# Routed-attention kernel: the stages of all five queues in another order within their slots

## The chip, the cores and the metric

The kernel runs on one core of a Trainium2 chip. The core has five engines that take their instructions strictly in the order of their own queue and wait for each other only by semaphores: TensorE (PE), VectorE (DVE), ScalarE (ACT), GpSimd (POOL) and SyncE (SP, which here only starts transfers). The metric is the time of one execution in microseconds (us), median of several runs.

## The reference, cut to what matters

```
mod = silu(c) @ wmod                       # six rows of 128 for each of 16 batches
h = layernorm(x) * (1 + ca) + sa           # x is 16 x 256 x 128
x = x + ga * causal_attention(h, W, b)     # one head of 128            -> phase A
h = layernorm(x) * (1 + cb) + sb
light = local_attention(rmsnorm(h))        # 2 windows of 128, 8 heads  -> phase L
s_q, idx_q = route(h, q_token, 128)        # 50 sequential iterations, then
s_kv, idx_kv = route(h, kv_token, 256)     # the top 128 of 256 rows    -> selection (T)
heavy = attention(rows idx_q over all rows, 8 heads)                  # -> phase H
x = x + gb * (light + scatter(heavy * s_q, idx_q))
```

## The kernel before, in words

Each batch goes through three phases, A, L and H, and each phase is cut into some dozens of small stages, every one belonging to one engine. Time is cut into slots. On each engine a list gives for every stage a phase, a lag and a function, and `run_slots` walks through the slots and, within a slot, through the list: a stage is issued for batch b when the slot is the batch's first slot plus the lag. Phase A starts a batch every two and a half slots; L starts one every four slots from slot 14, H one every four slots from slot 78, so that H follows L without a gap. Entries marked T are asked in every slot and do the selection (slots 49 to 76 or so), some weight preparation, and the first gather. The lists do nothing but fix the order of each queue: what really sets a start is the order together with the semaphores. A lag that changes by four therefore moves a stage past one whole batch of its neighbours.

The heavy stage of batch b, in the order of its data: GpSimd gathers the 128 chosen rows with an indirect DMA (`gather`, L416), PE transposes them (`row_transpose`, L830), projects queries (`project_q`, L839) and keys, and multiplies them (`scores_h`, L872) into four units u of two heads each. For each unit DVE takes the negated maximum (`neg_max_h`, L1281), ACT the exponentials with their sums (`exps_h`, L613), DVE the reciprocal (`recip_h`, L1287), POOL the scaling (`normalise_h`, L411, tile pr0 to pr3), PE the transpose (`p_transpose_h`, L883, all four units through the one PSUM bank 4), and ACT its copy (`pt_evac_h`, L623). DVE also moves the projected values out of PSUM (`v_evac_h`, L1275) and the attention's output (`o_evac_h`, L1294). Then come `values_h` (L898), `out_heavy` (L910), `finish_heavy` on DVE (L1300), and `scatter` (L434), an indirect DMA from POOL that adds 128 rows to the output.

The light stage has the same chain with four units of four heads: `neg_max` (L1136), `exps` (L570), `recip` (L1142), `normalise` (L399), `p_transpose` (L794). `select_1`, `select_2` and `select_3` put the iterations of the routing (L1182) and the rounds of the top-128 search (L1204 to L1208) between DVE's stages.

```
for t in range(END):
    for phase, lag, f, *unit in stages:
        ...
            b, rest = divmod(t - lag - (L0 if phase == "L" else H0), 4)
            if rest == 0 and 0 <= b < B:
                f(b, *unit)
```

Of the kernel before, what the change touches and what calls it, by code (L numbers as in the profile page):

```python
# [46 lines left out]
def run_slots(stages):  # L47

    for t in range(END):
        for phase, lag, f, *unit in stages:  # L50
            if phase == "A":
                if t - lag in A_AT:
                    f(A_AT.index(t - lag))
            elif phase == "T":
                f(t)
            else:
# [5 lines that stand above are left out]
def adaln_routed_attention(nc, x, w_attn, b_attn, gamma_l, wq_l, wkv_l, wo_l, q_tok, kv_tok,  # L62
                           gamma_h, wq_h, wkv_h, wo_h, c, wmod, out):
    with ExitStack() as ctx:
# [204 lines left out]
        def emptied(use, b):  # L269

            order = sorted((A_AT[i] + lag, n, u, i) for i in range(B) for n, (u, lag) in enumerate(A_LAGS.items())
                           if a_bank(u, i) == a_bank(use, b))
            n = [(u, i) for _, _, u, i in order].index((use, b))
            return evacuation(*order[n - 1][2:]) if n else (None, 0)
# [45 lines left out]
        def _(pool):  # L320
# [109 lines left out]
            def scatter(b):  # L430
                pool.wait_ge(hv["fin"], b + 1)
                if b == 0:
# [1 line left out]
                pool.indirect_dma_start(out_rows, bass.IndirectOffsetOnAxis(rows_at[:, b:b + 1], 0), rt[b % 2][:, :], None,  # L434
                                        compute_op=ALU.add).then_inc(hv[f"out{b % 2}"], 16)

            run_slots([("L", 5, normalise, 1), ("A", 12, xhat), ("L", 13, add_light), ("A", 8, ln2_rstd),
                       ("T", 0, gather_first), ("H", 9, normalise_h, 3), ("L", 4, normalise, 0), ("A", 11, rms),
                       ("A", 7, residual), ("H", 6, normalise_h, 0), ("H", 6, normalise_h, 1), ("H", 6, normalise_h, 2),
                       ("H", 1, gather), ("L", 6, normalise, 3), ("H", 19, scatter), ("L", 5, normalise, 2),  # L440
                       ("A", 9, modulate)])


        @block.scalar
        def _(act):
# [171 lines left out]
            def pt_evac_h(b, u):  # L617
                g = 4 * b + u
                act.wait_ge(hv["PTp"], g + 1)
                if g == 0:  # L620
# [1 line left out]
                at_least(act, hv["Op"], b)  # L622
                act.activation(pt[u][:, :], ps[4][:, :], ACT.Copy).then_inc(hv["PT"], 1)  # L623

            run_slots([("A", 6, pt_evac_a), ("H", 8, pt_evac_h, 3), ("H", 3, k_evac_h), ("L", 7, pt_evac_act, 2),
                       ("A", 5, exps_a), ("T", 0, cd_act), ("H", 6, exps_h, 3), ("L", 6, pt_evac_act, 1),
                       ("A", 2, h_evac), ("L", 5, exps, 2), ("L", 3, k_evac_l), ("H", 5, exps_h, 1), ("L", 2, q_evac_l),
                       ("L", 4, exps, 0), ("H", 6, pt_evac_h, 0), ("A", 13, xt_hi), ("H", 5, exps_h, 2),
                       ("A", 3, qk_evac), ("H", 1, xq_evac), ("L", 7, pt_evac_act, 3), ("L", 4, exps, 1),
                       ("L", 6, exps, 3), ("A", 10, squares), ("L", 5, pt_evac_act, 0), ("A", 1, ln1),  # L630
                       ("H", 2, q_evac_h), ("L", 9, o_evac), ("H", 7, pt_evac_h, 2), ("H", 4, exps_h, 0), ("A", 9, ln2),
                       ("H", 6, pt_evac_h, 1), ("L", 4, v_evac_l)])


        @block.tensor
        def _(pe):
# [267 lines left out]
            def out_heavy(b):  # L904
# [4 lines left out]
                for q in range(4):  # L909
                    mm = pe.matmul(ps[5][:, 0:D], oT[b % 2][:, q, :], wo_h_sb[:, q, :], start=(q == 0), stop=(q == 3))  # L910
                mm.then_inc(hv["outp"], 1)

            run_slots([("H", 12, out_heavy), ("L", 2, project_q_l), ("L", 9, values), ("L", 8, p_transpose, 3),
                       ("A", 6, p_transpose_a), ("L", 4, scores), ("H", 8, p_transpose_h, 3), ("A", 4, scores_a),
                       ("L", 5, project_v), ("T", 0, heavy_piece), ("H", 1, row_transpose), ("H", 7, p_transpose_h, 1),
                       ("L", 7, p_transpose, 2), ("H", 2, project_q), ("L", 5, p_transpose, 0), ("H", 5, project_vh),
                       ("L", 6, p_transpose, 1), ("T", 0, selection), ("H", 3, project_kh_0), ("L", 3, project_k_l),
                       ("A", 2, h_transpose), ("H", 4, scores_h), ("A", 3, query_key), ("H", 8, values_h),
                       ("H", 3, project_kh_1), ("H", 7, p_transpose_h, 2), ("A", 13, x_transpose), ("A", 7, values_a),
                       ("L", 10, out_light), ("H", 5, p_transpose_h, 0), ("A", 4, value_a)])  # L920


        @block.vector
        def _(dve):
# [371 lines left out]
            def finish_heavy(b):  # L1296
# [3 lines left out]
                dve.scalar_tensor_tensor(rt[k][:, :], ps[5][:, 0:D], selT[:, 2, b:b + 1], mod_bc[:, b, 3, :],  # L1300
                                         ALU.mult, ALU.mult).then_inc(hv["fin"], 1)

            run_slots([("H", 4, k_evac_h), ("T", 0, late_mean), ("H", 5, recip_h, 0), ("H", 4, neg_max_h, 0),
                       ("H", 5, neg_max_h, 3), ("L", 6, neg_max, 3), ("H", 6, recip_h, 1), ("L", 9, o_evac_l),
                       ("A", 5, neg_max_a), ("T", 0, select_1), ("L", 4, neg_max, 0), ("L", 5, recip, 1),
                       ("A", 11, route), ("H", 4, neg_max_h, 1), ("A", 5, v_evac), ("L", 7, recip, 3),
                       ("A", 8, ln2_stats), ("L", 2, q_evac_l), ("L", 4, neg_max, 1), ("H", 7, recip_h, 3),
                       ("A", 8, aggregate), ("A", 4, mask_max), ("A", 11, norm_squares), ("L", 5, v_evac_l),
                       ("H", 12, finish_heavy), ("H", 6, recip_h, 2), ("L", 7, pt_evac, 2), ("A", 9, neg_mean_rstd2),
                       ("T", 0, select_2), ("H", 4, neg_max_h, 2), ("T", 0, weights), ("L", 3, k_evac_l),  # L1310
                       ("A", 11, keep_scores), ("A", 7, attn_out), ("H", 6, v_evac_h), ("A", 8, var_eps),
                       ("L", 5, pt_evac, 0), ("H", 10, o_evac_h), ("L", 5, recip, 2), ("T", 0, select_3),
                       ("A", 13, xt_lo), ("L", 6, pt_evac, 1), ("L", 4, recip, 0), ("L", 7, pt_evac, 3),
                       ("A", 5, recip_a), ("L", 11, finish_light), ("L", 4, neg_max, 2)])


_INS = ["L0_attn_x", "L0_attn_W", "L0_attn_b", "L0_ffn_gamma_light", "L0_ffn_wq_light", "L0_ffn_wkv_light",
# [20 lines left out]
```

## Time and profile before

| | |
|---|---|
| runs | 501.89, 500.12, 501.69 us; median 501.69 |
| the profiled execution | 501.88 us, span 500.1 us |
| mean granted TensorE clock | 0.986 of 2.4 GHz |
| busy share of the span | PE 90%, DVE 69%, ACT 69%, POOL 53% |

The span runs from the first to the last recorded instruction; what lies around it is 1.8 us. Phase A fills the first 50 us alone, A and L overlap up to about 200 us, L and the selection share 200 to 310 us, and from 331 us on only H runs. A busy share over the whole span mixes these stages, so the stages are read apart.

### The profile page before, as it was taken

What the parts mean: (1) busy time and instruction counts of PE and PEld (TensorE: products, weight loads), DVE (VectorE), ACT (ScalarE), POOL (GpSimd) and SP (SyncE); (2) the same over time, 40 slices, a digit from 0 to 9 for tenths busy, and PEclk for the clock granted to TensorE, in tenths of its full rate; (3) what the DMA queues carried; (4) which work ended last, traced back from release to release, by engine and by line L of the source; (5) the groups of instructions that cost most, each with busy time, mean ns of one, the idle gap of its engine ahead of it and who ended that gap; (6) DMA issues with size and microseconds to landing.
All of it is one profiled execution on the core that took longest, in us unless ns stands there. A gap on an engine that the chain in (4) does not pass through costs nothing.

```text
span 500.1 us, 11927 instructions
## 1 busy us (share of the span) xinstructions
PE 447.7 (90%) x4021; PEld 390.7 (78%) x4021; DVE 346.6 (69%) x1130; ACT 346.5 (69%) x1260; POOL 263.8 (53%) x297
## 2 busy tenths in 40 slices
PE   3676888999899989988997989999999999999994
PEld 1464777888898977877886977889888889888883
DVE  6767788778788998789779984545546564556551
ACT  2268898778798868857776757767666777667761
POOL 7316566375566676331333334554555666655655
PEclk9999999999999999989999889999999999999998
DMA  8860000000001010000000000100010000110002
GB/s 223 252 263 23 13 11 12 12 23 23 12 22 32 5 32 23 22 12 2 12 13 10 12 2 18 33 17 7 11 18 13 12 12 11 17 18 11 7 7 21
DMA packets 18107, 16.26 MB, mean 33 GB/s; under 512 B 1952, under 2 KB 16816, under 8 KB 17792
## 3 DMA queue, kind: packets, MB, share of 16 engines
q1 hardware_dynamic: 14048, 11.70, 7.4%
q0 software_dynamic: 3248, 3.41, 4.2%
q8 instruction: 32, 0.52, 0.4%
q10 hardware_dynamic: 752, 0.40, 0.3%
q14 instruction: 27, 0.22, 0.2%
HBM read 10.23 MB, written 5.28 MB: 31 GB/s over the span
## 4 chain that ended last, share of the span: by engine, by line
PE 49%; DVE 11%; POOL 4%; issue 4%; ACT 3%; POOLq 0%; ACTq 0%; DVEq 0%
PE bank L872 6%; PE bank L883 5%; PE bank L898 5%; PE bank L780 4%; PE bank L639 4%; PE bank L641 4%; PE bank L640 4%; PE bank L810 4%; PE bank L839 3%; PE bank L910 3%; DVE cd_min L1182 2%; ACT pr L570 2%; PE bank L794 2%; POOL pr L399 2%; PE bank L821 2%
## 5 line engine op out<-in xcount | busy, mean ns | idle before, releaser
L399 POOL TENSOR_TENSOR pr<-pr,rinv 128x512 f32<-128x512 f32 x64 | 66.8, 1044 | 100.6 <-DVE rinv L1142 100.3
L411 POOL TENSOR_TENSOR pr<-pr,rinv 128x512 f32<-128x512 f32 x64 | 72.8, 1158 | 63.5 <-DVE rinv L1287 63.5
L570 ACT ACTIVATE pr<-bank,nmx 128x128 f32<-128x128 f32 x256 | 90.5, 378 | 20.1 <-DVE nmx L1136 20.1
L613 ACT ACTIVATE pr<-bank,nmx 128x256 f32<-128x256 f32 x128 | 59.5, 488 | 19.3 <-DVE nmx L1281 19.3
L1281 DVE TENSOR_REDUCE nmx<-bank 128x2 f32<-128x512 f32 x64 | 41.9, 682 | 35.0 <-PE bank L872 35.0
L623 ACT ACTIVATE pt<-bank 128x512 f32<-128x512 f32 x64 | 38.2, 597 | 27.5 <-PE bank L883 27.5
L570 ACT ACTIVATION_READ_ACCUMULATOR pr<-bank,nmx 128x1 f32 x256 | 55.8, 218 | 0.0
L794 PE MATMUL bank<-ident,pr 128*128 128x128 f32 x256 | 39.2, 275 | 11.6 <-POOL pr L399 9.8
L1136 DVE TENSOR_REDUCE nmx<-bank 128x4 f32<-128x512 f32 x64 | 42.3, 673 | 6.8 <-PE bank L780 6.6
L794 PEld LDWEIGHTS bank<-ident,pr 128*128 128x128 f32 x256 | 29.5, 140 | 17.8 <-POOL pr L399 12.4
L883 PE MATMUL bank<-ident,pr 128*128 128x128 f32 x256 | 38.9, 274 | 2.3 <-ACT pt L623 2.3
L780 PE MATMUL bank<-KT,QT 64*128 64x128 f32 x512 | 36.7, 299 | 0.6 <-DVE KT L1113 0.2
L780 PEld LDWEIGHTS bank<-KT,QT 64*128 64x128 f32 x512 | 33.7, 207 | 3.5 <-issue 3.3
L582 ACT ACTIVATE pt<-bank 128x512 f32<-128x512 f32 x35 | 21.2, 606 | 19.6 <-PE bank L794 19.6
L883 PEld LDWEIGHTS bank<-ident,pr 128*128 128x128 f32 x256 | 29.3, 140 | 5.9 <-POOL pr L411 2.0
L810 PE MATMUL bank<-pt,V 128*64 128x128 f32 x512 | 32.3, 280 | 0.0
L872 PE MATMUL bank<-KT,QT 64*128 64x256 f32 x256 | 32.0, 389 | 0.0
L898 PEld LDWEIGHTS bank<-pt,V 128*64 128x64 f32 x512 | 27.6, 137 | 5.1 <-issue 5.1
L898 PE MATMUL bank<-pt,V 128*64 128x128 f32 x512 | 31.5, 276 | 0.0
L821 PE MATMUL bank<-wo_l_sb,oT 128*128 128x128 f32 x256 | 31.3, 275 | 0.0
L1267 DVE COPY KT<-bank 128x512 f32<-128x512 f32 x16 | 11.1, 692 | 28.6 <-PE bank L641 28.6
L810 PEld LDWEIGHTS bank<-pt,V 128*64 128x64 f32 x512 | 28.5, 140 | 2.5 <-issue 1.3
(222 smaller groups left out, 1318.7 us busy)
## 6 DMA issues: line engine op xcount, KB each, us to landing
mod_bc<-mod_rows_scratch SPq DMA_DIRECT2D x1, 3072.0 KB, 11.5
X<-in_L_attn_x SPq DMA_DIRECT2D x4, 512.0 KB, 9.0
xh_scratch<-xhs SPq DMA_DIRECT2D x16, 128.0 KB, 1.8
out<-X SPq DMA_DIRECT2D x16, 128.0 KB, 1.8
mod_bc<-mod_rows_scratch SPq DMA_DIRECT2D x1, 1024.0 KB, 4.5
wkv_raw<-in_L_ffn_wkv_light SPq DMA_DIRECT2D x1, 512.0 KB, 10.7
wmod_sb<-in_L_wmod ACTq DMA_DIRECT2D x1, 384.0 KB, 5.4
wq_raw<-in_L_ffn_wq_heavy POOLq DMA_DIRECT2D x1, 256.0 KB, 7.1
```

The source lines that it names most:

```text
L399: pool.tensor_tensor(q, q, rinv[u][:, :, None].broadcast_to([P, 4, P]), ALU.mult)\
L411: pool.tensor_tensor(q, q, rinv[u][:, 0:2, None].broadcast_to([P, 2, N]), ALU.mult)\
L570: act.activation(pr[u][:, i * P:(i + 1) * P], ps[bank][:, i * P:(i + 1) * P], ACT.Exp, bias=nmx[u][:, i:i + 1], accum_out=sums[u][:, i:i + ...
L613: act.activation(pr[u][:, i * N:(i + 1) * N], ps[bank][:, i * N:(i + 1) * N], ACT.Exp, bias=nmx[u][:, i:i + 1], accum_out=sums[u][:, i:i + ...
L780: mm = pe.matmul(ps[SCORE_BANKS[w][i]][:, c * P:(c + 1) * P], QT[b % 2][rows, c, t], KT[b % 2][rows, c, t], start=True, stop=True)
L794: mm = pe.transpose(ps[4][:, i * P:(i + 1) * P], pr[u][:, i * P:(i + 1) * P], ident[:, :])
L810: mm = pe.matmul(ps[VALUE_BANKS[w]][i * DH:(i + 1) * DH, q * P:(q + 1) * P], V[b % 2][:, w, h * DH:(h + 1) * DH], pt[2 * w + i][:, q * P:( ...
L872: mm = pe.matmul(ps[SCORE_BANKS[n][i]][:, m * N:(m + 1) * N], QT[b % 2][rows, c, 0:NQ], KT[b % 2][rows, c, :], start=True, stop=True)
L883: mm = pe.transpose(ps[4][:, i * P:(i + 1) * P], pr[u][:, i * P:(i + 1) * P], ident[:, :])
L898: mm = pe.matmul(ps[6][i * DH:(i + 1) * DH, c * NQ:(c + 1) * NQ], V[b % 2][:, w, h * DH:(h + 1) * DH], pt[2 * n + i][:, (2 * m + w) * P:(2 ...
L1136: dve.tensor_reduce(nmx[u][:, :], ps[SCORE_BANKS[u // 2][u % 2]][:, :].rearrange("p (h t) -> p h t", h=4), AX.X, ALU.max, negate=True).the ...
L1281: dve.tensor_reduce(nmx[u][:, 0:2], ps[SCORE_BANKS[u // 2][u % 2]][:, :].rearrange("p (h t) -> p h t", h=2), AX.X, ALU.max, negate=True).t ...
```

## The change

No function is touched: the four lists of `run_slots` for POOL, ACT, PE and DVE are replaced by lists with the same entries in another order and with other lags. The list of SP stays. Of the diff two lines of POOL's list are shown; the rest has the same form:

```
-                       ("H", 1, gather), ("L", 6, normalise, 3), ("H", 19, scatter), ("L", 5, normalise, 2),
...
+                       ("L", 5, normalise, 2), ("H", 12, scatter), ("T", 0, gather_first), ("H", 5, normalise_h, 3),
```

In the queues themselves most of the heavy and light stages keep their neighbours: many lags and list positions change together so that the same cyclic order comes out. Three places where it does not are shown.

The first is POOL's queue in the middle of the heavy phase. L411 is `normalise_h` (pr0 to pr3 are the four units of a batch), L434 the scatter, L416 the gather. Before, one batch reads:

```order
L411 TENSOR_TENSOR pr0<-pr0,rinv0 128x512
L411 TENSOR_TENSOR pr1<-pr1,rinv1 128x512
L411 TENSOR_TENSOR pr2<-pr2,rinv2 128x512
L434 DMA out<-rt0,rows_at 4096x128
L411 TENSOR_TENSOR pr3<-pr3,rinv3 128x512
L416 DMA xg0<-xh_scratch,rows_at 128x128
```

and in the changed kernel:

```order
L411 TENSOR_TENSOR pr0<-pr0,rinv0 128x512
L411 TENSOR_TENSOR pr1<-pr1,rinv1 128x512
L434 DMA out<-rt0,rows_at 4096x128
L416 DMA xg0<-xh_scratch,rows_at 128x128
L411 TENSOR_TENSOR pr2<-pr2,rinv2 128x512
L411 TENSOR_TENSOR pr3<-pr3,rinv3 128x512
```

The scatter has moved ahead of unit 2, and the gather from behind unit 3 to the place right behind the scatter. The scatter is that of batch b-2 where it was that of batch b-3, b being the batch whose units are scaled. The pair of scatter and gather stands so in twelve batches (2 to 13); batches 0 and 1 have no scatter yet, and 14 and 15 no gather any more.

The second place is DVE's queue over the same batch (nmx are the maxima, rinv the reciprocals, V and oT the copies out of PSUM, rt the finished heavy rows). Before:

```order
L1281 TENSOR_REDUCE nmx0<-bank0 128x2
L1281 TENSOR_REDUCE nmx1<-bank7 128x2
L1300 SCALAR_TENSOR_TENSOR rt0<-bank5,selT,mod_bc 128x128
L1281 TENSOR_REDUCE nmx2<-bank2 128x2
L1287 RECIPROCAL rinv0<-sums0 128x2
L1281 TENSOR_REDUCE nmx3<-bank3 128x2
L1287 RECIPROCAL rinv1<-sums1 128x2
L1287 RECIPROCAL rinv2<-sums2 128x2
L1275 TENSOR_SCALAR V0<-bank0,selT 128x512
L1275 TENSOR_SCALAR V0<-bank7,selT 128x512
L1294 COPY oT1<-bank6 128x512
L1287 RECIPROCAL rinv3<-sums3 128x2
```

and in the changed kernel:

```order
L1281 TENSOR_REDUCE nmx0<-bank0 128x2
L1281 TENSOR_REDUCE nmx1<-bank7 128x2
L1287 RECIPROCAL rinv0<-sums0 128x2
L1281 TENSOR_REDUCE nmx2<-bank2 128x2
L1300 SCALAR_TENSOR_TENSOR rt0<-bank5,selT,mod_bc 128x128
L1287 RECIPROCAL rinv1<-sums1 128x2
L1281 TENSOR_REDUCE nmx3<-bank3 128x2
L1275 TENSOR_SCALAR V0<-bank0,selT 128x512
L1275 TENSOR_SCALAR V0<-bank7,selT 128x512
L1287 RECIPROCAL rinv2<-sums2 128x2
L1294 COPY oT1<-bank6 128x512
L1287 RECIPROCAL rinv3<-sums3 128x2
```

The reciprocal of unit 0 has moved ahead of the third maximum, and the reciprocal of unit 2 behind the two copies of V. On PE the only stage of the heavy cycle that moves is `row_transpose` (L830), from behind `values_h` to the place between the transpose of unit 2 and `out_heavy`. On ACT the copy of the keys moves behind the copy of unit 2, and that of the gathered rows ahead of the exponentials.

The third place is DVE's queue in the light phase while the top-128 search runs (L1204, L1207 and L1208 are one round; QT and KT are copies of projected queries and keys). Before, from the fourth maximum of a batch on:

```order
L1136 TENSOR_REDUCE nmx<-bank 128x4
L1204 MAX top_all<-left 32x8
L1207 MATCH_REPLACE left<-top_all,left 32x256
L1208 MAX_INDEX top_at<-top_all,left 32x8
L1113 COPY QT<-bank 128x512
...
L1142 RECIPROCAL rinv<-sums 128x4
L1204 MAX top_all<-left 32x8
L1207 MATCH_REPLACE left<-top_all,left 32x256
L1208 MAX_INDEX top_at<-top_all,left 32x8
L1113 COPY KT<-bank 128x512
```

where "..." are two more rounds, and in the changed kernel:

```order
L1136 TENSOR_REDUCE nmx<-bank 128x4
L1113 COPY QT<-bank 128x512
L1204 MAX top_all<-left 32x8
L1207 MATCH_REPLACE left<-top_all,left 32x256
L1208 MAX_INDEX top_at<-top_all,left 32x8
...
L1142 RECIPROCAL rinv<-sums 128x4
L1113 COPY KT<-bank 128x512
```

with two more rounds at "..." too. The copies have moved ahead of a round each; between the maximum and the reciprocal of the same unit stand the same three rounds and one copy as before.

## Rows read from the trace of the kernel before

**Rows 1.** Stretch, length, busy PE, PEld, DVE, ACT, POOL, clock, DMA share, GB/s.
```profile
40.00:200.00 160.00, 145.68 (x1306) 129.03 (x1305) 132.41 (x507) 130.89 (x523) 98.92 (x129) 1.00 0.06 19
200.00:318.00 118.00, 105.46 (x1013) 93.33 (x1011) 92.60 (x301) 81.72 (x329) 41.70 (x44) 0.96 0.04 13
331.00:469.00 138.00, 138.00 (x1287) 121.77 (x1285) 75.39 (x168) 96.26 (x299) 83.10 (x75) 1.00 0.09 13
```

**Rows 2.** Chain that ended last over one heavy batch: start, length, piece.
```profile
416.40 1.93 PE bank L872 x16
...
420.23 0.26 PE bank L830
...
426.53 0.51 PE bank L883 x4
427.05 1.06 PE bank L872 x7
```

**Rows 3.** Timeline of the same batch, POOL: start, length, instruction, idle before it.
```profile
419.81 3.04 POOL L411 TENSOR_TENSOR pr<-pr,rinv 128x512 f32<-128x512 f32 x3 [3.59 <-DVE rinv L1287]
423.01 1.60 POOL L434 DMA_INDIRECT out<-rt,rows_at  x1 [0.15 <-issue]
424.07 1.62 POOL L411 TENSOR_TENSOR pr<-pr,rinv 128x512 f32<-128x512 f32 x1
425.86 1.00 POOL L416 DMA_INDIRECT xg<-xh_scratch,rows_at  x1 [0.16 <-issue]
```

**Rows 4.** Timeline of the same batch, ACT, DVE and PE's weight loads.
```profile
419.06 0.20 ACT L613 ACTIVATION_READ_ACCUMULATOR pr<-bank,nmx 128x1 f32 x1
...
419.57 0.16 DVE L1287 RECIPROCAL rinv<-sums 128x2 f32<-128x2 f32 x1
...
420.86 0.23 ACT L613 ACTIVATION_READ_ACCUMULATOR pr<-bank,nmx 128x1 f32 x1
...
421.12 0.17 DVE L1287 RECIPROCAL rinv<-sums 128x2 f32<-128x2 f32 x1 [0.73 <-ACT pr L613]
421.30 1.41 DVE L1275 TENSOR_SCALAR V<-bank,selT 128x512 f32<-128x512 f32 x2
...
422.62 0.68 DVE L1294 COPY oT<-bank 128x512 f32<-128x512 f32 x1
...
424.94 0.46 PEld L883 LDWEIGHTS bank<-ident,pr 128*128 128x128 f32 x4
...
425.37 0.97 PEld L910 LDWEIGHTS bank<-wo_h_sb,oT 128*128 128x128 f32 x8
```

**Rows 5.** Timeline of the last batch and the last scatters.
```profile
483.68 3.04 POOL L411 TENSOR_TENSOR pr<-pr,rinv 128x512 f32<-128x512 f32 x3 [4.78 <-DVE rinv L1287]
...
486.88 0.42 PEld L883 LDWEIGHTS bank<-ident,pr 128*128 128x128 f32 x4 [0.99 <-POOL pr L411]
...
491.57 1.57 POOL L434 DMA_INDIRECT out<-rt,rows_at  x1 [0.30 <-issue]
```

**Rows 6.** Tile xg: transfers of the gather, from issue to landing.
```profile
DMA to landing us min/median/max: 2.5/2.6/4.1
```

**Rows 7.** Timeline where L passes into H, POOL and PE.
```profile
304.78 1.10 POOL L416 DMA_INDIRECT xg<-xh_scratch,rows_at  x1 [0.16 <-issue]
...
307.28 1.97 PE L810 MATMUL bank<-pt,V 128*64 128x128 f32 x32
...
312.30 0.99 POOL L416 DMA_INDIRECT xg<-xh_scratch,rows_at  x1
313.31 1.05 POOL L399 TENSOR_TENSOR pr<-pr,rinv 128x512 f32<-128x512 f32 x1
```

**Rows 8.** Timeline of one light batch during the top-128 search, PE and DVE.
```profile
270.01 0.39 PE L639 MATMUL bank<-XT_hi,K_w_lo 128*128 128x256 f32 x1 [0.79 <-DVE QT L1113]
...
272.36 0.14 DVE L1142 RECIPROCAL rinv<-sums 128x4 f32<-128x4 f32 x1
...
273.68 0.66 PE L794 MATMUL bank<-ident,pr 128*128 128x128 f32 x4 [2.69 <-POOL pr L399]
```

More of the change, by code:

```diff
@@ L435, in scatter @@
                                         compute_op=ALU.add).then_inc(hv[f"out{b % 2}"], 16)
-            run_slots([("L", 5, normalise, 1), ("A", 12, xhat), ("L", 13, add_light), ("A", 8, ln2_rstd),
-                       ("T", 0, gather_first), ("H", 9, normalise_h, 3), ("L", 4, normalise, 0), ("A", 11, rms),
-                       ("A", 7, residual), ("H", 6, normalise_h, 0), ("H", 6, normalise_h, 1), ("H", 6, normalise_h, 2),
-                       ("H", 1, gather), ("L", 6, normalise, 3), ("H", 19, scatter), ("L", 5, normalise, 2),
-                       ("A", 9, modulate)])
+            run_slots([("H", 1, gather), ("A", 10, modulate), ("L", 12, add_light), ("A", 11, rms),
+                       ("H", 5, normalise_h, 2), ("H", 4, normalise_h, 1), ("A", 7, residual), ("L", 4, normalise, 0),
+                       ("A", 8, ln2_rstd), ("L", 6, normalise, 3), ("A", 11, xhat), ("H", 2, normalise_h, 0),
+                       ("L", 5, normalise, 2), ("H", 12, scatter), ("T", 0, gather_first), ("H", 5, normalise_h, 3),
+                       ("L", 4, normalise, 1)])
         @block.scalar
@@ L623, in pt_evac_h @@
                 act.activation(pt[u][:, :], ps[4][:, :], ACT.Copy).then_inc(hv["PT"], 1)
[L625 to L632, printed above, removed]
+            run_slots([("H", 6, pt_evac_h, 0), ("A", 6, pt_evac_a), ("H", 4, k_evac_h), ("H", 5, exps_h, 3),
+                       ("A", 2, h_evac), ("L", 2, q_evac_l), ("L", 8, pt_evac_act, 3), ("L", 7, pt_evac_act, 2),
+                       ("L", 3, k_evac_l), ("L", 4, exps, 0), ("L", 5, exps, 2), ("T", 0, cd_act), ("A", 13, xt_hi),
+                       ("A", 3, qk_evac), ("L", 5, pt_evac_act, 0), ("H", 8, pt_evac_h, 3), ("L", 4, exps, 1),
+                       ("A", 1, ln1), ("L", 6, pt_evac_act, 1), ("L", 6, exps, 3), ("L", 9, o_evac), ("H", 2, q_evac_h),
+                       ("H", 7, pt_evac_h, 1), ("A", 9, ln2), ("H", 0, xq_evac), ("H", 4, exps_h, 0),
+                       ("H", 4, exps_h, 1), ("H", 4, exps_h, 2), ("A", 4, exps_a), ("H", 7, pt_evac_h, 2),
+                       ("A", 10, squares), ("L", 4, v_evac_l)])
         @block.tensor
@@ L911, in out_heavy @@
                 mm.then_inc(hv["outp"], 1)
[L913 to L920, printed above, removed]
+            run_slots([("H", 7, p_transpose_h, 1), ("A", 6, p_transpose_a), ("H", 3, project_kh_0), ("L", 4, scores),
+                       ("A", 4, scores_a), ("H", 5, project_vh), ("H", 5, p_transpose_h, 0), ("L", 5, project_v),
+                       ("H", 8, p_transpose_h, 2), ("L", 5, p_transpose, 0), ("L", 7, p_transpose, 2),
+                       ("H", 0, row_transpose), ("H", 2, project_q), ("H", 3, project_kh_1), ("L", 3, project_k_l),
+                       ("L", 6, p_transpose, 1), ("H", 12, out_heavy), ("A", 2, h_transpose), ("A", 3, query_key),
+                       ("A", 13, x_transpose), ("A", 7, values_a), ("H", 8, p_transpose_h, 3), ("H", 4, scores_h),
+                       ("A", 4, value_a), ("L", 8, values), ("T", 0, selection), ("L", 7, p_transpose, 3),
+                       ("T", 0, heavy_piece), ("L", 10, out_light), ("H", 8, values_h), ("L", 1, project_q_l)])
         @block.vector
@@ L1301, in finish_heavy @@
                                          ALU.mult, ALU.mult).then_inc(hv["fin"], 1)
[L1303 to L1314, printed above, removed]
@@ new lines, in _ @@
+            run_slots([("H", 7, neg_max_h, 3), ("L", 5, recip, 0), ("A", 5, v_evac), ("H", 5, neg_max_h, 2),
+                       ("H", 4, k_evac_h), ("L", 5, neg_max, 2), ("L", 6, neg_max, 3), ("L", 9, o_evac_l),
+                       ("H", 7, v_evac_h), ("L", 2, q_evac_l), ("T", 0, select_1), ("L", 12, finish_light),
+                       ("L", 8, pt_evac, 3), ("L", 4, neg_max, 0), ("A", 11, route), ("H", 4, neg_max_h, 0),
+                       ("L", 4, neg_max, 1), ("A", 4, mask_max), ("H", 4, neg_max_h, 1), ("L", 5, recip, 1),
+                       ("L", 7, recip, 3), ("T", 0, weights), ("A", 8, ln2_stats), ("A", 8, aggregate),
+                       ("L", 5, v_evac_l), ("H", 13, finish_heavy), ("L", 7, pt_evac, 2), ("A", 11, norm_squares),
+                       ("H", 7, recip_h, 2), ("H", 11, o_evac_h), ("L", 3, k_evac_l), ("A", 11, keep_scores),
+                       ("T", 0, late_mean), ("A", 8, var_eps), ("T", 0, select_2), ("L", 5, pt_evac, 0),
+                       ("A", 7, attn_out), ("A", 4, neg_max_a), ("T", 0, select_3), ("A", 9, neg_mean_rstd2),
+                       ("H", 7, recip_h, 3), ("A", 5, recip_a), ("L", 5, recip, 2), ("A", 13, xt_lo),
+                       ("L", 6, pt_evac, 1), ("H", 4, recip_h, 0), ("H", 6, recip_h, 1)])
```

## The prediction

> **What bounds the kernel now.** Read first the busy time by stretch [rows 1]: the reader is to see that the stages differ. From 331 to 469 us, where only the heavy phase runs, PE is busy for all of 138.00 us; between 40 and 200 us it is idle for 160.00 - 145.68 = 14.3 us, and between 200 and 318 us for 118.00 - 105.46 = 12.5 us, there at a mean clock of 0.96. Then read the chain that ended last over one heavy batch [rows 2]: from `scores_h` at 416.40 to the next `scores_h` at 427.05, 10.65 us, it is PE from end to end. So in the heavy phase nothing can be won by order, and whatever makes PE wait there is added in full, once per batch. Whether it comes to that is a question of slack, and that is read from the timeline of the same batch [rows 3, 4].
>
> **The change in the heavy phase, step by step.** Times are those of the batch whose `scores_h` starts at 416.40.
>
> The transpose of unit 2 starts with its weight load at 424.94 [rows 4]. It needs unit 2 from POOL. Before, POOL scales units 0, 1 and 2 in one stretch from 419.81 to 422.85 (3.04 us, 1.01 each) [rows 3]. How long PE takes to see that is shown where it does wait: in the last batch POOL ends such a stretch at 483.68 + 3.04 = 486.72 and the weight load that it releases starts at 486.88, 0.16 later [rows 5]. The slack of unit 2 is thus 424.94 - 422.85 - 0.16 = 1.93 us.
>
> In the changed kernel scatter and gather stand between units 1 and 2.
>
> 1. Start of unit 0. Its reciprocal moves ahead of the third maximum. It then starts when the exponentials are done: their last row ends at 419.06 + 0.20 = 419.26, and DVE follows such an end by 421.12 - (420.86 + 0.23) = 0.03 [rows 4]. So 419.29 instead of 419.57, and POOL starts at 419.81 - 0.28 = 419.53.
> 2. Units 0 and 1: 2 x 1.01, to 421.56. The reciprocal of unit 1 comes later than before, after one maximum and the finished rows, but still before unit 0 is done.
> 3. Scatter: 0.15 of issue and 1.60 [rows 3], from 421.71 to 423.31. Its rows come from `finish_heavy` of batch b-2, which DVE has done before the reciprocal of unit 1; so no wait.
> 4. Gather: 0.16 of issue and 1.00 [rows 3], from 423.47 to 424.47. Two DMAs issued one after the other do not stand in this trace without a wait beside them; the 0.30 ahead of the second last scatter is the nearest row [rows 5], which is 0.14 more.
> 5. Unit 2. Its reciprocal now stands behind both copies of V; they end at 421.30 + 1.41 = 422.71 and the reciprocal with them, long before 424.47. What a scaling takes behind an indirect DMA: behind the scatter it ended at 424.07 + 1.62 = 425.69, which is 1.08 after the scatter's end [rows 3]; behind a gather it took 0.02 and 1.05 [rows 7]. So unit 2 ends at 425.55, and the transpose's weight load starts at 425.71: 0.77 us later than before.
> 6. Behind that transpose PE now also has `row_transpose`. Its 0.26 of the chain [rows 2] was spent ahead of the values' projection, and is now spent behind the wait; ahead of the wait the time saved buys nothing. It overlaps its neighbours in part, so 0 to 0.26; I take 0.13.
>
> Unit 3 (426.6 on POOL) is needed by PE only behind `row_transpose` and `out_heavy`, whose load alone started 0.43 after that of unit 2 and took 0.97 [rows 4]; it is in time. The copy of the keys on ACT, now behind that of unit 2, lies beside the transpose of unit 3 (0.51 [rows 2]) and `out_heavy`, and `scores_h` behind them does not wait for it. What comes after `scores_h` shifts with it, since maxima, exponentials, reciprocals and POOL all hang on it: the wait is not caught up.
>
> So a batch with both DMAs costs 0.77 + 0.13 = 0.90 us, with bounds of 0.77 and 0.77 + 0.14 + 0.26 = 1.17. Twelve batches have both: 10.8 us, bounds 9.2 and 14.0. Batches 0 and 1 lack the scatter, 14 and 15 the gather: with 1.0 to 1.8 us less on POOL they stay within the 1.93 + 0.28 us. In the last batch the transposes are paced by their copies through one bank, and the last scatter by the last `finish_heavy`; both keep their order. I put the tail at 0.
>
> **The rest of the change.** At the seam `row_transpose` of batch 0 now stands ahead of the light `values` that PE starts at 307.28, and waits for a gather issued at 304.78 [rows 7]; by the longest landing, 4.1 [rows 6], that is 308.9, a wait of up to 1.6 us. The exponentials that follow have slack of about that, so I take 0.3. In the light phase the copies of QT and KT move ahead of a search round. QT ends a wait of 0.79, but behind it PE waits 2.69 for unit 3 [rows 8], which hangs on the reciprocal at 272.36; between this and the maximum stand the same three rounds and one copy, so it comes no earlier. The wait moves and does not shrink. For phases A and L together, where ACT, DVE and POOL swap many neighbours by one place, I find shifts of some tenths of a us in both directions and no row that decides the sign: I take 0, and from -5 to +4, well inside the 26.8 us that PE is idle there.
>
> **Sum.** 501.9 (the profiled execution) + 10.8 + 0.3 + 0 = 513.0; its median stands 0.2 lower, so 512.8 us.
>
> **Rivals.**
>
> The landing of the gather. PE's `row_transpose` of batch b+2 used to come a third of a batch after its gather, and now follows unit 2 of batch b, 0.43 behind the weight load: at 426.14. The gather starts at 423.47; with 2.5 or 2.6 [rows 6] it lands at 426.0 or 426.1, just in time. With the 4.1 of the longest it would land at 427.6 and cost 1.4 more per batch: 513 + 17 = 530. The median speaks against it, since 4.1 was one transfer of sixteen; for it speaks that a scatter now stands right ahead in the same queue. A delay of 0.5 gives 519.
>
> The scatter gets slower beside DVE. It now runs from 421.7 to 423.3, beside the copies of V and oT (1.41 and 0.68 [rows 4]). If it had to wait for both: 2.1 more, twelve times, 538. Against it: a scatter that began at 423.01 beside the copy of oT, which ran to 423.30, took 1.60 [rows 3], against 1.57 in the tail [rows 5]. The Trainium skill, page "SBUF — State Buffer", section "Who interferes with whom", says that GpSimd cannot write descriptors while a DVE copy or tensor_scalar holds both ports; by that alone this rival would come true. Its page "VectorE: DVE Perf Modes", section "Why PSUM operands drop a tier", says that an operand in PSUM rules the two-port mode out, and these two read PSUM; by both together there is no wait, as the row has it.
>
> POOL is not held. The row after the scatter starts at 424.07, before the scatter's end at 424.61 [rows 3]. If only the 1.06 up to that start were the price and the long 1.62 behind it were for another reason, unit 2 would end at about 425.0, and the loss shrinks to 0.2 us; with the front on the good side, the time is 501 to 504. Against it: 1.62 is 0.61 above the usual 1.01, about the 0.54 of overlap.
>
> The front gives it back. To be faster than 499.2 the new order of phases A and L, above all on DVE, must take away at least 13.6 of the 26.8 us for which PE is idle between 40 and 318 us [rows 1]. From 8.6 us on the change is lost in the noise. Against it speaks that unit 3's reciprocal stands where it stood [rows 8].
>
> **How the numbers follow.** Within 0.5%, about 2.5 us, a measurement of this kernel cannot tell a time from no change. Forecast (the pair holds POOL, 508 to 518): 0.64. The landing adds to it (518 to 530): 0.12. Scatter slowed by DVE: 0.03. POOL not held: 0.10, of which 0.08 within 0.5% and 0.02 slower. The front gives back over 8.6 us: 0.11, half of it faster. So slower 0.81, same 0.13, faster 0.06. The range: 501.9 + 9.2 - 5 = 506.1 below and 501.9 + 14.0 + 4 = 519.9 above. It leaves out most of the two cases at the low side and the far part of the landing.
>
> **What would show it.** In the heavy phase the chain must have a wait of PE for POOL's scaling (L411) ahead of the third of the four transposes (L883), some 0.8 us, in twelve batches, with a batch at 11.5 us in place of 10.65; POOL's rows must read two scalings, scatter, gather, two scalings, without idle time between. Batches 0, 1, 14 and 15 must lack the wait. A wait of PE at L830 for the transfer would show the first rival, a scatter above 1.7 us the second. The prediction is wrong if a scaling can start while the indirect DMA ahead of it still holds POOL without ending later, or if 40 to 318 us becomes shorter or longer by more than 5 us.

## The result, and the profile after

The changed kernel takes 506.56 us (median of 4 runs, 505.57 to 507.61) against 501.79 for the kernel before; the ratio is 1.0102, with an interval of 1.0070 to 1.0134 (the two medians alone give 1.0095). It is slower, as forecast, but by 4.8 us and not by 11. The profiled execution took 506.06 us, with a span of 504.2 us.

The first view is busy time by stretch, of the changed kernel, with the columns of [rows 1].

```profile
40.00:200.00 160.00, 150.99 (x1390) 135.05 (x1390) 127.52 (x518) 135.22 (x547) 100.62 (x130) 1.00 0.07 21
200.00:318.00 118.00, 105.02 (x998) 93.09 (x997) 91.73 (x297) 82.11 (x326) 42.85 (x44) 0.96 0.04 12
331.00:469.00 138.00, 130.58 (x1192) 113.04 (x1190) 69.46 (x156) 87.89 (x277) 79.17 (x71) 1.00 0.09 12
```

Two things moved, in opposite directions. In the heavy stretch PE lost its full busy share: 130.58 of 138.00. Between 40 and 200 us PE is busier than in [rows 1], 150.99 for 145.68, and DVE less, 127.52 for 132.41. The starts of PE's stages date this. The first heavy scores start at 311.25, which is 7.50 us earlier than the 318.75 of before; from there to the end of the span it is 193.00 us, where it was 181.32. So -7.5 in front and +11.7 behind, together +4.2.

**The heavy phase.** POOL's rows in one batch of the changed kernel (start, length, instruction, idle before it), to be held against [rows 3]:

```profile
384.18 2.04 POOL L411 TENSOR_TENSOR pr<-pr,rinv 128x512 f32<-128x512 f32 x2 [4.32 <-DVE rinv L1287]
386.38 1.59 POOL L434 DMA_INDIRECT out<-rt,rows_at  x1 [0.15 <-issue]
388.28 0.99 POOL L416 DMA_INDIRECT xg<-xh_scratch,rows_at  x1 [0.30 <-issue]
389.28 2.05 POOL L411 TENSOR_TENSOR pr<-pr,rinv 128x512 f32<-128x512 f32 x2
```

and PE's rows of that batch and of one two batches later:

```profile
390.40 0.66 PE L883 MATMUL bank<-ident,pr 128*128 128x128 f32 x4 [0.62 <-POOL pr L411]
390.89 0.27 PE L830 MATMUL bank<-ident,xg 128*128 128x128 f32 x1
...
413.35 0.66 PE L883 MATMUL bank<-ident,pr 128*128 128x128 f32 x4 [0.63 <-POOL pr L411]
414.21 0.33 PE L830 MATMUL bank<-ident,xg 128*128 128x128 f32 x1 [0.20 <-DMA xg<-xh_scratch,rows_at]
```

The reader sees two scalings, scatter, gather, two scalings with nothing but issue between them, and PE waiting for the third scaling. From one `scores_h` to the next it is 10.64 or 10.65 us in the kernel before, from the second batch on; here nine of the twelve batches with both transfers take 11.44 to 11.59 (mean 11.49), and three take 11.89 to 11.97. In these three the chain that ended last runs through the gather's landing, in place of the unbroken PE of [rows 2]:

```profile
407.12 2.04 POOL pr L411 x2
409.17 0.15 issue
409.32 1.61 POOL out L434
410.93 0.30 issue
411.24 2.94 DMA xg<-xh_scratch,rows_at
414.17 0.04 issue
414.21 0.33 PE bank L830
```

**The front.** The gain grows in the eight light batches beside which phase A still runs. From their first `scores` (L780) to the ninth batch's it was 143.20 us (57.14 to 200.34) and is 135.86 (57.22 to 193.08). In these stretches PE waited 9.6 us before and 4.5 after, and nearly all that went are waits for DVE (7.6 before, 2.6 after). The other 2 us show as PE's own busy time, 133.12 before and 131.21 after for the same work; no row says why. The clock is not it: its granted share is 1.00 over these batches in both kernels, as in all the kernels of the table below. From the waits of PE, kernel before (total, times, longest):

```profile
PE bank L639 <- DVE V L1125: 1.9, 3, 1.3
...
PE bank L675 <- DVE va L1032: 1.2, 2, 0.9
PE bank L794 <- DVE pt L1150: 1.0, 1, 1.0
```

None of the three is left after. DVE issued the same 440 instructions in 111.00 us in place of 120.03. Grouped by line over the same stretches (busy us, then mean ns of one), before:

```profile
L1096 DVE CUSTOM_DVE_ANT_0 rprod<-h,tok_bc 128x128 f32<-128x128 f32 x52 | 19.1, 422 | 0.0
L1046 DVE TENSOR_SCALAR nmxa<-mxa 128x2 f32<-128x2 f32 x10 | 3.8, 382 | 0.0
L1083 DVE SCALAR_TENSOR_TENSOR nm<-mv,rs 128x2 f32<-128x2 f32 x12 | 3.3, 274 | 0.0
```

and after:

```profile
L1096 DVE CUSTOM_DVE_ANT_0 rprod<-h,tok_bc 128x128 f32<-128x128 f32 x52 | 12.8, 300 | 0.0
L1083 DVE SCALAR_TENSOR_TENSOR nm<-mv,rs 128x2 f32<-128x2 f32 x12 | 1.8, 152 | 0.0
L1046 DVE TENSOR_SCALAR nmxa<-mxa 128x2 f32<-128x2 f32 x10 | 1.6, 157 | 0.0
```

Instructions of one size, on the same data, take 0.16 us on average in one order and 0.38 in the other. The timeline of the kernel before tells when:

```profile
120.45 1.04 POOL L399 TENSOR_TENSOR pr<-pr,rinv 128x512 f32<-128x512 f32 x1 [0.76 <-DVE rinv L1142]
121.45 0.79 POOL L404 TENSOR_TENSOR X<-X,tmp 128x256 f32<-128x256 f32 x1
124.75 1.04 POOL L399 TENSOR_TENSOR pr<-pr,rinv 128x512 f32<-128x512 f32 x1 [0.71 <-DVE rinv L1142]
...
120.48 1.17 DVE L1096 CUSTOM_DVE_ANT_0 rprod<-h,tok_bc 128x128 f32<-128x128 f32 x1
121.58 0.82 DVE L1096 CUSTOM_DVE_ANT_0 rprod<-h,tok_bc 128x128 f32<-128x128 f32 x1
122.33 0.28 DVE L1096 CUSTOM_DVE_ANT_0 rprod<-h,tok_bc 128x128 f32<-128x128 f32 x1
125.17 0.64 DVE L1046 TENSOR_SCALAR nmxa<-mxa 128x2 f32<-128x2 f32 x1
```

Each stretched DVE instruction ends as the POOL instruction beside it ends: 120.48 + 1.17 = 121.65 against 121.49, 122.40 against 122.24, 125.81 against 125.79. A routing product that meets none takes 0.28. It looks as if DVE waited POOL's instruction out.

All the other cases say the same. Of the 52 routing products in these batches 13 take over 0.30 us before and 2 after; each of them ends 0.14 or 0.15 behind a POOL instruction of 128x256 or 128x512, and all the others take 0.26 to 0.29. The same split holds in the six kernels of the table below: 2 long ones in e1, 6 in e3, 7 in e4, 12 in e5, 13 in e6 and in e11, and no exception. The 128x2 instructions (L1046, L1077, L1083) split likewise: every one over 0.2 us ends 0.01 to 0.03 behind such a POOL instruction.

The Trainium skill, page "SBUF — State Buffer", section "Who interferes with whom", has a rule for this: DVE and GpSimd share a pair of ports; a DVE instruction with two inputs in SBUF contends with a GpSimd instruction that reads SBUF, a tensor_scalar does so in a two-port mode, and whoever comes second is blocked for the whole instruction. The rows agree in who waits and until when; that these tensor_scalars run in a two-port mode no row shows. In one thing the rows are narrower than the rule: beside POOL's own 128x2 instructions (L365 and L384, some 0.70 us each) nothing waited; the small product for the mean (L1083) took 0.143 to 0.152 us inside them, and there the rows decide. The rule also says that a tensor_reduce on trn2 never contends, which experiment e6 tries.

### The profile page after: what moved, and what is told of

Read it like the earlier page. It is cut to its first block, busy times and chain, and to the rows that moved or that the text cites. A ratio compares the mean times of both kernels' runs of the same rounds, so it can differ in the third digit from the quotient of the medians.

```text
span 504.2 us, 11927 instructions
## 1 busy us (share of the span) xinstructions
PE 448.6 (89%) x4021; PEld 391.0 (78%) x4021; DVE 335.3 (66%) x1130; ACT 345.3 (68%) x1260; POOL 263.6 (52%) x297
## 4 chain that ended last, share of the span: by engine, by line
PE 34%; POOL 15%; DVE 13%; issue 6%; ACT 3%; DMA 2%; POOLq 0%; ACTq 0%
POOL pr L411 7%; POOL out L434 4%; PE bank L872 4%; PE bank L780 4%; PE bank L883 3%; PE bank L810 3%; PE bank L821 3%; PE bank L794 3%; PE bank L910 3%; DVE cd_min L1182 3%; PE bank L639 2%; PE bank L641 2%; PE bank L640 2%; DVE nmx L1136 2%; DVE nmx L1281 2%
## 5 line engine op out<-in xcount | busy, mean ns | idle before, releaser
L399 POOL TENSOR_TENSOR pr<-pr,rinv 128x512 f32<-128x512 f32 x64 | 66.6, 1042 | 75.5 <-DVE rinv L1142 75.0
L411 POOL TENSOR_TENSOR pr<-pr,rinv 128x512 f32<-128x512 f32 x64 | 66.6, 1080 | 74.1 <-DVE rinv L1287 73.9
L780 PE MATMUL bank<-KT,QT 64*128 64x128 f32 x512 | 36.8, 299 | 1.3 <-DVE KT L1113 1.3
L780 PEld LDWEIGHTS bank<-KT,QT 64*128 64x128 f32 x512 | 33.8, 208 | 4.4 <-issue 4.2
## 6 DMA issues: line engine op xcount, KB each, us to landing
mod_bc<-mod_rows_scratch SPq DMA_DIRECT2D x1, 3072.0 KB, 11.7
```

The source lines that it names most:

```text
L399: pool.tensor_tensor(q, q, rinv[u][:, :, None].broadcast_to([P, 4, P]), ALU.mult)\
L411: pool.tensor_tensor(q, q, rinv[u][:, 0:2, None].broadcast_to([P, 2, N]), ALU.mult)\
L780: mm = pe.matmul(ps[SCORE_BANKS[w][i]][:, c * P:(c + 1) * P], QT[b % 2][rows, c, t], KT[b % 2][rows, c, t], start=True, stop=True)
```

## The experiments

Each kernel was run in five rounds beside the kernel before (501.5 to 501.8 us). "Front" are the entries of phases A, L and T in the lists, "heavy" those of H.

**e1: front of the changed kernel, heavy part of the one before**, on all four engines. `finish_light` stands at the end of slot 11 in place of early in slot 12. Of DVE's list:

```diff
-                       ("A", 5, neg_max_a), ("T", 0, select_1), ("L", 4, neg_max, 0), ("L", 5, recip, 1),
...
+                       ("L", 5, pt_evac, 0), ("H", 6, v_evac_h), ("A", 7, attn_out), ("A", 4, neg_max_a),
...
```

> The kernel before, with the changed order of phases A, L and T on all four engines and its own order of phase H. Theory: the two parts are independent; the front is 7.5 us shorter in the changed kernel (the first heavy scores start at 311.25 in place of 318.75) and the heavy phase takes its old 181.25 us from there. So 492.5 of span, 494.4 us, the heavy batch back at 10.65 us. Rival: the shorter front is bound to the new heavy order (a seam that only fits together with it), and is given back at the seam: 499 to 502 us.

Measured: 495.05 us (494.06 to 496.66), ratio 0.9861, interval 0.9839 to 0.9884. The batch is back at 10.64 to 10.65. The two halves of the change are independent, and the front half by itself is a gain.

**e2: POOL's heavy order alone**, in the kernel before:

```diff
-                       ("A", 7, residual), ("H", 6, normalise_h, 0), ("H", 6, normalise_h, 1), ("H", 6, normalise_h, 2),
-                       ("H", 1, gather), ("L", 6, normalise, 3), ("H", 19, scatter), ("L", 5, normalise, 2),
...
+            run_slots([("L", 5, normalise, 1), ("H", 5, gather), ("A", 12, xhat), ("L", 13, add_light),
+                       ("A", 8, ln2_rstd), ("T", 0, gather_first), ("H", 9, normalise_h, 2),
+                       ("H", 8, normalise_h, 1), ("L", 4, normalise, 0), ("A", 11, rms), ("A", 7, residual),
+                       ("H", 6, normalise_h, 0), ("L", 6, normalise, 3), ("H", 16, scatter),
...
```

> The kernel before, with the changed order of phase H on POOL alone (scaling 0, 1, scatter, gather, scaling 2, 3); all else as before. Theory: POOL's order alone makes the heavy phase slower. The start of unit 0 is not 0.28 earlier here, so unit 2 is 0.77 + 0.28 = 1.05 us late in twelve batches: 12.6 us, 514.4 us, with a wait of PE for POOL ahead of unit 2 and none for the gather, since the transpose of the gathered rows stays behind the values. Rival: the moves on DVE, ACT and PE carry the heavy loss: 502 to 504 us.

Measured: 514.81 us, ratio 1.0269, interval 1.0243 to 1.0295. The twelve batches take 11.67 to 11.73, which is 1.05 more than 10.64: the expected 0.77 + 0.28 as it stood. So POOL's order carries the heavy loss by itself. The chain of this kernel, one batch:

```profile
414.58 2.04 POOL pr L411 x2
416.62 0.16 issue
416.78 1.61 POOL out L434
418.39 0.30 issue
418.69 0.99 POOL xg L416
419.68 0.03 issue
419.71 1.06 POOL pr L411
420.76 0.04 issue
420.81 0.66 PE bank L883 x4
```

The scaling behind the gather ends 1.07 after it, and PE follows in 0.04. The issue between two indirect DMAs is 0.30, where the forecast took 0.16.

**e3 and e4: the front of the changed kernel on DVE alone, and on POOL alone.** e3 has the list of which two lines stand at e1; e4:

```diff
-            run_slots([("L", 5, normalise, 1), ("A", 12, xhat), ("L", 13, add_light), ("A", 8, ln2_rstd),
...
+            run_slots([("A", 10, modulate), ("L", 12, add_light), ("A", 11, rms), ("H", 9, normalise_h, 3),
...
```

> The kernel before, with the changed order of phases A, L and T on DVE alone. Theory of the collisions (DVE instructions that read SBUF wait out a POOL instruction that runs beside them): the negated maxima and the small products for the mean, which the DVE list moves, fall from 382 and 284 ns to about 155 each, 3.6 us of DVE time in eight light batches, and the routing products change by whatever hits them; the time falls by 2 to 4 us to 498 to 500. Rival, that the new orders remove waits for semaphores and no collisions: the time falls by up to 7.5 us with these means unchanged, or not at all.

> The kernel before, with the changed order of phases A, L and T on POOL alone. Theory of the collisions: the routing products on DVE (407 ns) fall to about 300 since POOL's scalings and additions no longer stand beside them, 5 us of DVE time in eight light batches, and the time falls by 3 to 5 us to 497 to 499. Rival of the waits: the routing products keep their 407 ns and the time moves, if at all, with POOL's waits for the variance (16.9 to 0.9 us) and the sums of squares (4.1 to 16.9 us).

**e5: the front on ACT and PE.** Of PE's list:

```diff
-            run_slots([("H", 12, out_heavy), ("L", 2, project_q_l), ("L", 9, values), ("L", 8, p_transpose, 3),
...
+                       ("T", 0, heavy_piece), ("L", 10, out_light), ("H", 5, p_transpose_h, 0), ("L", 1, project_q_l)])
```

> The kernel before, with the changed order of phases A, L and T on ACT and PE, and its own on DVE and POOL. Theory of the collisions: nothing is gained here, since DVE and POOL alone set which instructions meet (DVE's order alone gave 3.8 us, POOL's alone 2.9, both with the other two engines 6.6): 501 to 502.5 us, with the negated maxima still at some 380 ns and the routing products near 400. Rival: the moves of ACT and PE take waits away by themselves: 499.5 us or less.

**e6: another form of one instruction, in the order of before:**

```diff
-                dve.tensor_scalar(nmxa[k][:, :], mxa[k][:, :], -1.0, None, ALU.mult).then_inc(a["nmx"], 1)
+                dve.tensor_reduce(nmxa[k][:, :], mxa[k][:, :, None], AX.X, ALU.max, negate=True).then_inc(a["nmx"], 1)
```

> The kernel before, in its own order, with the negated maxima of phase A computed by a tensor_reduce with negate over one element in place of a tensor_scalar by -1: the same values, the same place, the same waits. Theory of the collisions: what waits for POOL is the form of the instruction (a reciprocal of the same size in SBUF takes 0.16 beside POOL's addition), so the mean falls from 382 to 150 to 200 ns, 1.8 to 2.3 us of DVE time over eight light batches, and the time by 1 to 2 us, to about 500. Rival: any DVE instruction that reads SBUF there waits for POOL, or the waits are for data: the mean stays near 380 and the time at 501.7.

**e11: two stages moved on DVE,** in the order of before:

```diff
-                       ("A", 5, neg_max_a), ("T", 0, select_1), ("L", 4, neg_max, 0), ("L", 5, recip, 1),
+                       ("T", 0, select_1), ("L", 4, neg_max, 0), ("L", 5, recip, 1), ("A", 11, route),
...
+                       ("A", 7, attn_out), ("A", 4, neg_max_a), ("H", 6, v_evac_h), ("A", 8, var_eps),
...
+                       ("A", 9, neg_mean_rstd2), ("A", 13, xt_lo), ("L", 6, pt_evac, 1), ("L", 4, recip, 0),
```

> The kernel before, with two stages moved on DVE alone: the negated maxima of phase A to a place behind the attention's output, and the small product for the mean to one behind the third part of the selection, as in the changed kernel. Theory of the collisions: whether an instruction meets a POOL instruction hangs on its place; the two means fall from 382 and 274 ns towards 155, 3 us of DVE time in eight batches, and the time by 1 to 2.5 us, 499 to 500.7 (less if the instructions behind them now meet POOL in their place, as the variance did when the negated maxima took another form). Rival: the gain of DVE's order comes from the copies for PE that stand elsewhere in it: 501 to 502.5 us.

What the six front kernels and the pair gave, with the profiles read over the eight light batches (first `scores` to the ninth batch's), DVE's busy time there, and the busy time of the routing products (L1096) and the negated maxima (L1046):

| kernel | ratio, interval | eight batches, us | DVE busy | L1096 | L1046 |
|---|---|---|---|---|---|
| before | 1 | 143.20 | 120.03 | 19.1 | 3.8 |
| e5 ACT and PE | 1.0007, 0.9990 to 1.0025 | 143.66 | 119.93 | 19.1 | 3.8 |
| e11 two stages | 1.0010, 0.9993 to 1.0027 | 142.03 | 118.16 | 19.4 | 1.6 |
| e6 other form | 0.9973, 0.9958 to 0.9988 | 142.14 | 119.11 | 19.3 | 1.4 |
| e4 POOL | 0.9946, 0.9925 to 0.9966 | 141.13 | 116.62 | 15.9 | 3.8 |
| e3 DVE | 0.9923, 0.9899 to 0.9948 | 137.80 | 114.64 | 15.6 | 1.6 |
| e1 all four | 0.9861, 0.9839 to 0.9884 | 135.85 | 111.03 | 12.8 | 1.6 |
| after | 1.0102, 1.0070 to 1.0134 | 135.86 | 111.00 | 12.8 | 1.6 |

DVE's order and POOL's order each give a part (497.93 and 498.78 us), ACT's and PE's nothing (502.53), and the parts add up: 3.8 + 2.9 against 6.6. e4 is the telling one of the two: it touches no DVE entry, and yet DVE's routing products shrink from 19.1 to 15.9 us. Their mean fell to 359 ns and not to the expected 300; e3 came out just below its expected 498. e3 also moves DVE's copies for PE, so how much of its 3.8 us is shorter instructions and how much is order is not separated.

e6 tries the cause itself. Its rows, POOL and DVE:

```profile
126.08 1.04 POOL L399 TENSOR_TENSOR pr<-pr,rinv 128x512 f32<-128x512 f32 x1 [0.71 <-DVE rinv L1142]
...
126.50 0.14 DVE L1046 TENSOR_REDUCE nmxa<-mxa 128x2 f32<-128x2 f32 x1
```

The negated maxima stand where they stood, beside the same POOL instruction, and run through it in 0.14 us; in all ten cases they took 0.140 to 0.148 us, where the tensor_scalar took 0.152 to 0.652. Six of the ten stand beside a large POOL instruction in either kernel: 0.32 to 0.65 us as a tensor_scalar, 0.14 to 0.15 as a tensor_reduce. So the wait is neither for data nor for a semaphore: it hangs on the form of the DVE instruction, as the rule of the Trainium skill's page has it. The section on the cores says that the engines wait for each other only by semaphores; here that is not the whole of it. The kernel gains 1.3 us (500.49). It would be more, but the next tensor_scalar of that kind, the variance (L1077), now meets POOL and rises from 2.6 to 3.6 us.

e11 missed its expectation: 502.19 us. Its two groups fell (L1046 to 1.6, L1083 from 3.3 to 2.0), again the variance rose to 3.6, and the eight batches became 1.17 us shorter; but they also started 1.25 later (58.39 for 57.14), and the first heavy scores start at 318.75 as before. Most of the late start is PE's clock. From 48.00 to 52.30 us, in the columns of [rows 1], first before and then e11:

```profile
48.00:52.30 4.30, 3.89 (x30) 3.48 (x29) 3.07 (x14) 3.01 (x12) 3.21 (x5) 1.00 0.10 30
48.00:52.30 4.30, 4.30 (x19) 3.68 (x20) 2.14 (x10) 1.86 (x7) 2.49 (x4) 0.60 0.10 30
```

In most of this stretch e11 had the lower of the clock's two levels, 1.2 GHz: four matmuls (L687) take 1.06 us in place of 0.61, and from the values of phase A (L710, 47.90 us) to the first light scores it is 1.07 us longer. Before the fall PE had waited 1.29 and 0.61 us (L695, L710), but so it had in the kernel before (1.30 and 0.61), where the clock stayed; why it fell is open. The profiled execution of e6 (502.47 us, with a median of 500.49) has the same fall, 0.61 in this stretch, so order alone does not decide it. Over its twelve runs e11 shows no gain all the same, and whether the clock is the reason in each of them is not shown.

**e7: in the changed kernel, only the transpose of the gathered rows put back** behind the values:

```diff
-                       ("H", 0, row_transpose), ("H", 2, project_q), ("H", 3, project_kh_1), ("L", 3, project_k_l),
+                       ("H", 2, project_q), ("H", 3, project_kh_1), ("L", 3, project_k_l), ("L", 6, p_transpose, 1),
...
+                       ("L", 10, out_light), ("H", 8, values_h), ("L", 1, project_q_l), ("H", 0, row_transpose)])
```

> The changed kernel, with only the transpose of the gathered rows put back behind the values on PE. Theory: its 0.13 behind the wait in twelve batches and the landing of the gather in three of them, some 0.45 each, go away, and PE's wait for POOL ahead of unit 2 stays: 506.6 - 1.6 - 1.4 = 503.6 us. Rival: PE has to wait for POOL anyway and the transpose fills nothing: 506 to 507 us, with the three long batches still there.

Measured: 539.68 us, ratio 1.0736, interval 1.0707 to 1.0766. Neither theory had this. ACT's rows show why:

```profile
400.52 0.28 ACT L587 ACTIVATE xq<-bank 128x128 f32<-128x128 f32 x1 [3.49 <-PE bank L830]
400.69 0.47 ACT L613 ACTIVATE pr<-bank,nmx 128x256 f32<-128x256 f32 x1
```

In the changed order ACT copies the transposed rows (`xq_evac`, L587) ahead of the exponentials of the next batch. With the transpose late on PE, ACT stands for 3.49 us with the exponentials queued behind, and then POOL and PE with it.

**e8: the same with the gather back behind unit 3** on POOL:

```diff
-            run_slots([("H", 1, gather), ("A", 10, modulate), ("L", 12, add_light), ("A", 11, rms),
+            run_slots([("A", 10, modulate), ("L", 12, add_light), ("A", 11, rms), ("H", 5, normalise_h, 2),
...
+                       ("H", 5, normalise_h, 3), ("L", 4, normalise, 1), ("H", 1, gather)])
```

> The changed kernel, with the gather put back behind unit 3 on POOL, and the transpose of its rows behind the values on PE; the scatter stays ahead of unit 2. Theory of the slack: unit 2 comes 1.3 us earlier than in the changed kernel, where PE waited 0.6 to 0.8 for it, so no batch waits, and the whole heavy loss of 11.7 us is gone: 494.5 to 495.5 us. Rival: an indirect DMA ahead of unit 2 costs more than its own time (its scaling ends late), and the scatter alone keeps PE waiting by 0.2 us or more in each batch: 497 us or more.

Measured: 525.42 us, ratio 1.0461, interval 1.0433 to 1.0489, batches of 12.66, with the same chain through L830 and L587. It says nothing of the slack; e9 and e10 repeat both with ACT's copy in its old place.

**e9: e7 with the copy behind the third exponentials:**

```diff
-                       ("H", 7, pt_evac_h, 1), ("A", 9, ln2), ("H", 0, xq_evac), ("H", 4, exps_h, 0),
+                       ("H", 4, exps_h, 0), ("H", 4, exps_h, 1), ("H", 4, exps_h, 2), ("H", 0, xq_evac),
...
```

> The changed kernel, with the transpose of the gathered rows back behind the values on PE, and now its copy on ACT back behind the third exponentials too (where it stood ahead of all four, ACT held them until PE had transposed the rows, and the kernel took 539.7 us). Theory: the wait of PE for POOL ahead of unit 2 stays; the 0.13 of the transpose in twelve batches and the landing in three of them, some 0.45 each, go away: 506.6 - 1.6 - 1.4 = 503.6 us, no batch of 11.9. Rival: PE waits for POOL anyway, and moving the rows gains nothing: 506 to 507 us.

Measured: 504.14 us, ratio 1.0050, interval 1.0033 to 1.0066. All twelve batches take 11.40 to 11.46, none 11.9. So POOL alone makes PE 0.77 us late, the transpose behind the wait (with its copy on ACT) adds 0.07 (11.49 against 11.42), and the three landings add 1.3 in all.

**e10: e8 with the same edit on ACT,** so that only the scatter stands ahead of unit 2.

> The same with the gather back behind unit 3 on POOL as well, so that only the scatter stands ahead of unit 2. Theory of the slack: unit 2 comes 1.3 us earlier than in the changed kernel, where PE waited 0.6 to 0.8 for it, so no batch waits and the heavy loss is gone: 494.5 to 495.5 us. Rival: the scaling behind an indirect DMA ends late whichever it is, and the scatter alone keeps PE waiting by 0.2 us or more in each batch: 497 us or more.

Measured: 494.15 us (492.73 to 494.88), ratio 0.9845, interval 0.9821 to 0.9869; every batch from the second on takes 10.64 or 10.65. The time is a little under the 494.5 to 495.5 expected, and the rival's 497 is out. POOL's rows of one:

```profile
380.65 2.03 POOL L411 TENSOR_TENSOR pr<-pr,rinv 128x512 f32<-128x512 f32 x2 [3.62 <-DVE rinv L1287]
382.84 1.60 POOL L434 DMA_INDIRECT out<-rt,rows_at  x1 [0.16 <-issue]
383.97 2.54 POOL L411 TENSOR_TENSOR pr<-pr,rinv 128x512 f32<-128x512 f32 x2
386.67 1.00 POOL L416 DMA_INDIRECT xg<-xh_scratch,rows_at  x1 [0.16 <-issue]
```

One indirect DMA fits into the slack of unit 2, two do not.

## Why the prediction was right in the heavy phase and wrong in its size

- **Steps 1 to 6, unit 2 late by 0.90 us in twelve batches, 10.8 us: right.** Measured 0.85 in nine of them, of which 0.77 is POOL's (e9) and 0.07 the transpose, forecast at 0.13. The twelve batches cost 11.5 us with the landings; with a first batch 0.2 longer the whole phase costs 11.7. That the 0.77 came out to the hundredth is luck: two indirect DMAs stand 0.30 apart and not 0.16 (0.30 was the bound), and PE follows POOL in 0.04 and not 0.16, which makes up for most of it. The 0.16 was read from a transpose [rows 5] that also had to wait for ACT's copy of the one before, and this ended at 486.77, 0.05 later than POOL.
- **The rival of the landing** (0.12) came true in part: three batches of twelve, some 0.45 each, 1.3 us. The gather landed in 2.94 to 3.03 us there, in 2.46 to 2.64 in the other nine. It was called "just in time" at 2.5 or 2.6. What makes these three later is open.
- **The scatter slowed beside DVE**: it did not happen: 1.59 to 1.63 in the twelve batches, as before. **POOL not held**: wrong, the scaling behind the gather ends 1.07 after it in e2.
- **The tail** at 0: 19.86 us from the last heavy scores to the end before, 19.90 after. **The seam** at 0.3: the last light batch's scores stand 12.97 us ahead of the first heavy ones, for 13.45 before, so nothing was lost; the transpose of the first rows did not wait.
- **The step that failed** is this: "For phases A and L together, where ACT, DVE and POOL swap many neighbours by one place, I find shifts of some tenths of a us in both directions and no row that decides the sign: I take 0, and from -5 to +4". It measured -7.5, beyond its bound of -5, which the prediction itself had named as a sign of being wrong. That 506.56 us still lies above the 506.1 at the low end of the range is luck: the front left its bound by 2.5 us, and the heavy phase cost 2.5 more than its own lower bound of 9.2. The step looked for waits between stages, which do move by some tenths. It did not look at what the instructions themselves cost: in the trace of before the same small instruction (L1046) takes between 0.152 and 0.652 us, which no queue explains, and DVE's busy time over eight light batches is 9.0 us (120.03 - 111.00) longer than in the new order, of which 7.3 (143.20 - 135.86) reach PE. e6 shows the meeting as the cause for one group of instructions. For the routing products, which are most of it (6.3 us), no run changed the form; there it rests on e4 and on every long one of them ending with a POOL instruction, without exception, in eight kernels. How the 9.0 us on DVE become 7.3 on PE was not followed wait by wait.
- **The rival "the front gives it back"** asked for 8.6 us and had a chance of 0.11; with 7.5 it came close. What spoke against it (the reciprocal of unit 3) concerned the selection stage, where indeed next to nothing moved: from the ninth batch's scores to the first heavy ones it is 118.17 us for 118.41.

## What to carry to other kernels

A reordering can change not only waits but the length of instructions: before costing one, look in the trace for a small instruction whose longest row is several times its shortest, see whether it ends with an instruction of another engine, and count how often the new order makes them meet; an instruction of another form can take it out of the way. A transfer that holds an engine's queue is costed by the slack of the next unit behind it, one at a time: here one indirect DMA was free and two cost 0.77 us a batch. And a stage is moved together with its consumer on the other engine: the transpose moved without its copy cost 33 us.

## What the runs showed of the hardware

- A 128x2 tensor_scalar or a 128x128 two-input product on DVE, both in SBUF, waits until a running POOL tensor_tensor of 128x256 or 128x512 ends: 0.64 in place of 0.15 us, 1.17 in place of 0.28. A tensor_reduce of 128x2 in SBUF does not (0.14 beside a POOL instruction of 1.04), and beside a POOL tensor_tensor of 128x2 (0.70) none of them does.
- Two indirect DMAs issued by POOL one behind the other stand 0.30 us apart, the second holding POOL for 0.99; a tensor_tensor behind a scatter or a gather ends 1.07 to 1.08 us after it, also where its row starts before the scatter's end.
